# Transposing the normalised tiles of a gated state-space and MLP layer by VectorE blocks and DRAM transfers instead of on TensorE

## The diff under test

Of the 32 normalised tiles, tiles 0 to 3 and tile 16 are still transposed on TensorE. The other 27 go another way. VectorE transposes all 32 by 32 blocks of `xn` in one instruction (`to_blocks`), four transfers store the result to DRAM, 512 KB in pieces of 512 bytes, and one transfer loads it back into `xw` with the blocks exchanged (`load_whole`). ScalarE and VectorE then make the parts of `xT` from `xw` instead of from PSUM. TensorE's `transposes` of those tiles fall away, with the wait ahead of them.

In phase 1 `norm_apply` of these tiles moves from the middle of an iteration to its end, one tile further ahead in the numbering (`i + 3` at the end of iteration i, not `i + 2` in its middle). In phase 2 it moves from after `hid_lo` 1 to after `hid_lo` 0, ahead of `add_down` and `true_sum`, and TensorE's first `down` of a tile waits for the two halves of `add_down` one after the other. To make room in SBUF, `bv` has one buffer instead of two and `raw` five instead of seven; two weights are staged in a part of `hres` instead, and the loads of the MLP weights wait until those are used. The making of the parts of the MLP weights is moved to other places in the iteration. The tiles' order in `xn` is renumbered.

```
+SQ = 32
+BLOCKS = P // SQ
+PE_TILES = 4
...
+        xb = sb("xb", [P, KD * BLOCKS, P], F32)
+        xw = sb("xw", [P, KD, COLS], F32)
...
-        bv = sb("bv", [P, 2, COLS], F32, phase1)
-        raw = sb("raw", [P, 7, KD, DIM], F32, phase1)
+        bv = sb("bv", [P, COLS], F32, phase1)
+        raw = sb("raw", [P, 5, KD, DIM], F32, phase1)
...
+        x_dram = nc.dram_tensor("x_dram", (KD * BLOCKS, SQ, BLOCKS, P), F32, kind="Internal").ap()
...
+        def on_pe(n):
+
+            return n < PE_TILES or n == TILES
+
+        def on_pe_to(n):
+            return min(n + 1, PE_TILES) + (n >= TILES)
+
+        def moved_to(n):
+            return n + 1 - on_pe_to(n)
+
+        def x_rows(n, k):
+
+            if on_pe(n):
+                return xt_ps[:, k, :].rearrange("p (r a i) -> p r a i", a=BLOCKS, i=SQ)
+            return xw[:, k, :].rearrange("p (a r i) -> p r a i", a=BLOCKS, i=SQ)
+
+        def x_part(n, part, k):
+            return x_of(n)[:, part, k, :].rearrange("p (r a i) -> p r a i", a=BLOCKS, i=SQ)
+
         def state(i):
...
+            def store_blocks(n):
+
+                sp.wait_ge(xb_set, moved_to(n))
+                if moved_to(n) > 1:
+                    sp.wait_ge(xw_loaded, 16 * (moved_to(n) - 1))
+                for a in range(BLOCKS):
+                    sp.dma_start(x_dram[:, :, a, :].rearrange("n j x -> j n x"),
+                                 xb[a * SQ:(a + 1) * SQ, :, :]).then_inc(xb_stored, 16)
+
+            def load_whole(n):
+                sp.wait_ge(xb_stored, 16 * BLOCKS * moved_to(n))
+                if not on_pe(n - 1):
+                    sp.wait_ge(xlo_set, 2 * n)
+                sp.dma_start(xw[:, :, :], x_dram.rearrange("(k b) j a x -> (b j) k (a x)", k=KD)).then_inc(xw_loaded, 16)
...
             for i in range(TILES):
                 sp.wait_ge(bvcopy_set, i + 1)
-                sp.dma_start(bv_dram[i], bv[:, i % 2, :]).then_inc(bv_stored[i % 2], 16)
+                sp.dma_start(bv_dram[i], bv[:, :]).then_inc(bv_stored, 16)
+                if PE_TILES <= i + 3 < TILES:
+                    store_blocks(i + 3)
...
-            for j in range(LAST):
+            for j in range(TILES):
+                if j < LAST:
+                    store_blocks(TILES + j + 1)
+                if j > 0:
+                    store(j - 1)
+                if j < LAST:
+                    load_whole(TILES + j + 1)
                 if j + BV_AHEAD < TILES:
...
-                if i + 2 < TILES:
+                if i + 2 < PE_TILES:
                     transposes(i + 2)
...
-                    if m == 0:
-                        if j > 0:
-                            pe.wait_ge(out_set, 2 * j)
-                        else:
-                            pe.wait_ge(yt_added, 4)
+                    if m == 0 and j == 0:
+                        pe.wait_ge(yt_added, 4)
                     for r in range(GROUPS):
+                        if m == 0 and j > 0 and r % 2 == 0:
+
+                            pe.wait_ge(out_set, 2 * j - 1 + r // 2)
                         c = (r % 2) * STATES + (r // 2) * P
                         for n, (ws, hs) in enumerate(parts):
...
-                    if j < LAST:
-                        if j + 2 < TILES:
-                            pe.wait_ge(p_set, j + 3)
-                        else:
-                            pe.wait_ge(yt_added, 2 * j + 4)
-                        transposes(TILES + j + 1)
...
-                    act.wait_ge(xt_done, 2 * n + k + 1)
-                    act.activation(x_of(n)[:, HI, k, :], xt_ps[:, k, :], ACT.Copy).then_inc(xhi_set, 1)
+                    if on_pe(n):
+                        act.wait_ge(xt_done, KD * on_pe_to(n - 1) + k + 1)
+                    else:
+                        act.wait_ge(xw_loaded, 16 * moved_to(n))
...
-                if i >= 2:
-                    act.wait_ge(bv_stored[i % 2], 16 * (i // 2))
-                act.activation(bv[:, i % 2, :], s_bank, ACT.Copy).then_inc(bvcopy_set, 1)
+                if i > 0:
+                    act.wait_ge(bv_stored, 16 * i)
...
-                    dve.wait_ge(xt_done, 2 * n)
+                    if on_pe(n - 1):
+                        dve.wait_ge(xt_done, KD * on_pe_to(n - 1))
+                    else:
+                        dve.wait_ge(xb_set, moved_to(n - 1))
                 for r in range(GROUPS):
-                    last = dve.tensor_scalar(xn[:, r, :], hres[:, (n % TILES) * GROUPS + r, :],
+
+                    g, s = divmod(r, 2)
+                    last = dve.tensor_scalar(xn[:, 2 * s + g, :], hres[:, (n % TILES) * GROUPS + r, :],
                                              mv[:, slot, r, 0:1], rstd[:, slot, r:r + 1], ALU.subtract, ALU.mult)
                 last.then_inc(xn_set, 1)
+
+            def to_blocks(n):
+
+                dve.wait_ge(xn_set, n + 1)
+                if moved_to(n) > 1:
+                    dve.wait_ge(xb_stored, 16 * BLOCKS * (moved_to(n) - 1))
+                dve.transpose(xb[:, :, :].rearrange("p n (r i) -> p r n i", i=SQ),
+                              xn[:, :, :].rearrange("p r (n j) -> p r n j", j=SQ)).then_inc(xb_set, 1)
 
             def x_lo(n):
                 for k in range(KD):
                     dve.wait_ge(xhi_set, 2 * n + k + 1)
-                    dve.tensor_tensor(x_of(n)[:, LO, k, :], xt_ps[:, k, :], x_of(n)[:, HI, k, :].bitcast(F32),
+                    dve.tensor_tensor(x_part(n, LO, k), x_rows(n, k), x_part(n, HI, k).bitcast(F32),
                                       ALU.subtract).then_inc(xlo_set, 1)
 
...
+                if i + 2 < PE_TILES:
                     norm_apply(i + 2)
                 if i < LAST:
                     gate(i + 1, 0)
                 if i + 3 < TILES:
                     norm_stats(i + 3)
-                if FIRST_PIECE + FF_PARTS <= i < FIRST_PIECE + 2 * FF_PARTS:
-                    largest_lo(i - FIRST_PIECE - FF_PARTS)
+                if FIRST_PIECE <= i < FIRST_PIECE + FF_PARTS:
+                    ff_lo(i - FIRST_PIECE)
+                if i >= TILES - 3:
+
+                    for n in range(2):
+                        largest_lo(2 * (i - TILES + 3) + n)
                 if i < LAST:
                     v_lo(i + 1, 0)
                 if i + 2 <= LAG:
                     x_lo(i + 2)
-                if FIRST_PIECE <= i < FIRST_PIECE + FF_PARTS:
-                    ff_lo(i - FIRST_PIECE)
+                if PE_TILES <= i + 3 < TILES:
+                    norm_apply(i + 3)
+                    to_blocks(i + 3)
             dve.wait_ge(lomax_set, FF_PARTS)
             dve.tensor_reduce(lo_max[:, FF_PARTS:], lo_max[:, 0:FF_PARTS], mybir.AxisListType.X,
                               ALU.max).then_inc(lomax_set, 1)
...
+                    if m == 1 and j < LAST:
+                        norm_apply(TILES + j + 1)
+                        to_blocks(TILES + j + 1)
                     if m == 1 and j > 0:
                         add_down(j - 1)
-                    if m == 2 and j < LAST:
-                        if j + 2 < TILES:
-                            true_sum(j + 2, xt_ps[:, 0, :])
-                        norm_apply(TILES + j + 1)
+                    if m == 2 and j + 2 < TILES:
+                        true_sum(j + 2, xt_ps[:, 0, :])
```

More of the change, by code:

```diff
@@ L107, in build @@
         phase2.close()
+        x_dram = nc.dram_tensor("x_dram", (KD * BLOCKS, SQ, BLOCKS, P), F32, kind="Internal").ap()
         bv_dram = nc.dram_tensor("bv_dram", (TILES, P, COLS), F32, kind="Internal").ap()
         shared = hres[:, SHARED_TILES * GROUPS:STAGED_TILES * GROUPS, :].rearrange("p (n k) d -> p n k d", k=KD)
-        power_at = [shared[:, n] for n in range(4)] + [raw[:, n] for n in (2, 3, 4, 5, 6, 0, 1, 2, 3, 4, 5)]
+        power_at = [shared[:, n] for n in range(4)] + [raw[:, n] for n in (2, 3, 4, 0, 1, 2, 3, 4, 0, 2, 4)]
         flat = hres[:, STAGED_TILES * GROUPS:, :].rearrange("p b n -> p (b n)").bitcast(I32)
@@ L117, in build @@
         raw_dn = raw_ff[:, 4 * HIDDEN:].rearrange("p (k n) -> p k n", k=KH)
+        raw_b, raw_c = (hres[:, STAGED_TILES * GROUPS + n * KD:STAGED_TILES * GROUPS + (n + 1) * KD, :] for n in range(2))
         xt_ps = ctx.enter_context(nc.psum_tensor("xt_ps", [P, 2, COLS], F32))
@@ L127, in build @@
         warm_set = sem("warm_set")
-        bv_stored = [sem("bv_stored0"), sem("bv_stored1")]
+        xb_set = sem("xb_set")
+        xb_stored = sem("xb_stored")
+        xw_loaded = sem("xw_loaded")
+        bv_stored = sem("bv_stored")
         bv_loaded = [sem("bv_loaded0"), sem("bv_loaded1")]
@@ L218, in _, with load @@
         def _(sp):
-            def load(n, w, loaded):
-                sp.dma_start(raw[:, n, :, :], w.rearrange("(k p) n -> p k n", p=P)).then_inc(loaded, 16)
+            def load(into, w, loaded):
+                sp.dma_start(into, w.rearrange("(k p) n -> p k n", p=P)).then_inc(loaded, 16)
+            def store_blocks(n):
[10 more added lines that the diff above has]
```

(58 more changed lines are left out.)

## The program it belongs to

```
x: 16 x 512 token ids, W: 256 x 50257 float32
def _layernorm(x): return (x - mean) / sqrt(var + 1e-5)          # over the last axis, 256 wide

h = take(W.T, x, axis=0)                                         # 16 x 512 x 256
# attention stand-in: gated input, then a linear recurrence over the 512 steps
xn = _layernorm(h)
u  = gelu(xn @ W_u.T + b_u) * sigmoid(xn @ W_g.T + b_g)          # 256 -> 256
uB = u @ Bm.T
s_t = s_(t-1) @ A.T + uB_t ;  y_t = s_t @ Cm.T + D               # lax.scan, s_0 = 0
h  = h + y
# gated MLP with integer weights times 1/127
xn = _layernorm(h)
h  = h + (silu(xn @ wg.T) * (xn @ wu.T)) @ wd.T                  # 256 -> 768 -> 256
```

## Baseline

| | |
|---|---|
| median of three runs | 586.91 us (586.41 to 587.07) |
| profiled execution | 586.87 us, span 585.1 us |
| PE busy | 578.7 us, 99% |
| PEld busy | 521.1 us, 89% |
| DVE busy | 409.5 us, 70% |
| ACT busy | 245.9 us, 42% |
| POOL busy | 159.3 us, 27% |
| granted clock of TensorE | 0.9 or more in all 40 slices, 1.00 as the mean |
| DMA | 30.17 MB, mean 52 GB/s |
| chain that ended last | PE 95%, DVE 2%, ACT 1% |

### One profiled run, no edit

The page is one execution under the profiler, slowest core; times in us unless marked ns, Lnnn a source line. Parts: engine busy times, 40 slices in busy tenths (PEclk is TensorE's granted clock), DMA queues, the critical chain, the costliest instruction groups (busy, mean ns, idle before and its releaser), DMA issues.

```text
span 585.1 us, 9509 instructions
## 1 busy us (share of the span) xinstructions
PE 578.7 (99%) x3666; PEld 521.1 (89%) x3666; DVE 409.5 (70%) x863; ACT 245.9 (42%) x432; POOL 159.3 (27%) x200
## 2 busy tenths in 40 slices
PE   9999999999999999999999999999999999999997
PEld 7888899998999899898998998998998998998986
DVE  3877677777777535877777777777777777777755
ACT  4655465554544431344244244244244244244333
POOL 6788876757753600100000000000000000000000
PEclk9999999999999999999999999999999999999999
DMA  6262212222110020001101101101101101101102
GB/s 191 82 226 83 81 55 64 73 64 73 55 54 19 20 72 20 18 20 40 51 19 41 51 18 39 53 19 44 47 19 44 48 19 45 46 1 38 37 1 75
DMA packets 16288, 30.17 MB, mean 52 GB/s; under 512 B 2801, under 2 KB 5489, under 8 KB 16241
## 3 DMA queue, kind: packets, MB, share of 16 engines
q1 hardware_dynamic: 11808, 20.35, 10.1%
q0 software_dynamic: 3072, 8.39, 4.9%
q10 hardware_dynamic: 1360, 0.79, 0.5%
HBM read 16.94 MB, written 12.58 MB: 50 GB/s over the span
## 4 chain that ended last, share of the span: by engine, by line
PE 95%; DVE 2%; ACT 1%; issue 0%; POOL 0%; DVEq 0%; ACTq 0%; POOLq 0%
PE up_ps L545 30%; PE st_ps L573 15%; PE up_ps L394 14%; PE st_ps L412 8%; PE xt_ps L357 7%; PE xt_ps L348 5%; PE st_ps L357 3%; PE xt_ps L423 3%; PE st_ps L423 3%; PE st_ps L365 2%; PE up_ps L501 1%; PE up_ps L365 1%; PE up_ps L442 1%; DVE xn L839 0%; POOL rstd L290 0%
## 5 line engine op out<-in xcount | busy, mean ns | idle before, releaser
L545 PE MATMUL up_ps<-xT,w_ff 128*128 128x512 f32 x768 | 193.2, 394 | 0.0
L545 PEld LDWEIGHTS up_ps<-xT,w_ff 128*128 128x128 f32 x768 | 137.8, 188 | 25.3
L774 ACT ACTIVATE work<-up_ps 128x512 f32<-128x512 f32 x96 | 57.7, 601 | 176.8 <-PE up_ps L545 176.8
L1006 DVE TENSOR_TENSOR work<-up_ps,work 128x512 f32<-128x512 f32 x96 | 66.2, 690 | 75.8 <-ACT work L774 74.5
L288 POOL TENSOR_SCALAR var_eps<-mv 128x4 f32<-128x4 f32 x32 | 7.5, 233 | 350.8 <-DVE mv L815 350.7
L573 PEld LDWEIGHTS st_ps<-w_ff,hT 128*128 128x128 f32 x752 | 96.7, 188 | 4.2
L573 PE MATMUL st_ps<-w_ff,hT 128*128 128x256 f32 x752 | 98.8, 281 | 0.0
L394 PE MATMUL up_ps<-xT,w 128*128 128x512 f32 x336 | 84.2, 399 | 0.0
L394 PEld LDWEIGHTS up_ps<-xT,w 128*128 128x128 f32 x336 | 61.3, 188 | 12.8
L280 POOL DMA_INDIRECT hres<-table,idx x64 | 65.7, 1026 | 19.3 <-issue 17.4
L999 DVE TENSOR_TENSOR hT<-work,hT 128x512 fp32r<-128x512 f32 x96 | 65.7, 684 | 2.1 <-ACT hT L781 0.6
(11 more groups left out here) (96 smaller groups left out, 620.4 us busy)
## 6 DMA issues: line engine op xcount, KB each, us to landing
out<-hres SPq DMA_DIRECT2D x15, 512.0 KB, 2.8
bv_dram<-bv SPq DMA_DIRECT2D x16, 256.0 KB, 2.0
s_in<-bv_dram SPq DMA_DIRECT2D x16, 256.0 KB, 2.6
hres<-table,idx POOLq DMA_INDIRECT x64, 2.8
hres<-w_gate SPq DMA_DIRECT2D x1, 768.0 KB, 4.8
hres<-w_up SPq DMA_DIRECT2D x1, 768.0 KB, 7.2
hres<-w_down SPq DMA_DIRECT2D x1, 768.0 KB, 9.1
out<-hres SPq DMA_DIRECT2D x2, 256.0 KB, 2.0
```

Of the source, the lines that this page charges most:

```text
L545: mm = pe.matmul(up_ps[:, 2 * (m % 2) + side, :], w_gu[:, ws, k, c:c + P], xT[:, rs, k, :], start=n == 0, stop=n == KD * len(parts) - 1)
L774: act.activation(silu[:, m % 2, :], up_ps[:, 2 * (m % 2), :], ACT.Silu, scale=SCALE).then_inc(silu_set, 1)
L1006: dve.tensor_tensor(hid[:, m % 2, :], up_ps[:, 2 * (m % 2) + 1, :], silu[:, m % 2, :], ALU.mult).then_inc(hid_set, 1)
```

## A guess before measuring

TensorE, busy 99% of the span, was taken to bound both phases. About 3 us gained in phase 1 and 9 us in phase 2 gave about 12 us together: 575 us, 8 chances in 10 for 566 to 588 us.

## Measured

The kernel now needs 4.3% more time.

The changed kernel takes 612.4 us (609.92 to 613.82, four runs) against 586.66 us of the kernel before on the same chip: 4.3% slower, ratio 1.0426 (1.0411 to 1.0441). The profiled execution took 609.92 us, with a span of 607.9 us.

A forecast was written before the change was run, and what follows sets the result against it.

The forecast's parts named there:

- The sum of phase 1: Phase 1, VectorE: statistics, root, normalisations and block transposition would put x's low part at about 135.6 us, not 134.94.
- The chain to TensorE's product: Phase 1: VectorE's 4.5 us chain becomes second limit, some 0.3 us slack; 12 iterations gain 0.2 to 0.4 us each.
- The block transposition at 1.1 to 1.3 us: VectorE's new instruction on 1024 elements per partition, estimated at 1.1 to 1.3 us from a 512-wide operation's 0.69 us.
- The round trip of the blocks through DRAM: Phase 2: store and load of 512 KB each way, 7 to 8 us, about the time before x is needed.
- Phase 2, the passage over the tiles that runs the MLP, gains 9 us: Phase 2, 15 tiles: 11.9 us of TensorE's work saved, less about 3 us of stalls, gives 9 us.
- The strongest way to the other side: Block transposition 2.2 us or more, or round trip beyond 10 us: about 594 us; chance of slower by over 0.2%: 0.12.

## Review

### Why the prediction was wrong

I forecast 575 us, with 566 to 588 us as the range; the kernel takes 612.4 us against 586.66 us.

The main cause is a collision of VectorE and GpSimd in phase 1, the passage over the tiles that computes the recurrence within the chunks. The change puts the normalisations of a tile (four `tensor_scalar` of VectorE, from SBUF to SBUF) directly behind the inverse root of the variance that GpSimd delivers. At that moment GpSimd begins to add the vector D to another tile's rows, four additions in 2.98 us. The four normalisations take 3.08 us there instead of 1.39, and they stand on the loop that sets the iteration, which is 13.97 us long instead of 12.2. With the additions left out (and with them VectorE's wait for them), and all else in place, the normalisations took 1.48 us, the iteration 12.38 us and the kernel 590.62 us: 21.8 of the 25.7 us came back. With only phase 1 on the new way, the kernel took 607.16 us, 20.3 us more than before the change. No run kept the additions and avoided every collision: an exchange of additions and gathers in GpSimd's order moved the collision to the low part of x, and the kernel took 615.78 us.

The Trainium skill, page "SBUF — State Buffer", section "Who interferes with whom", gives a mechanism: VectorE and GpSimd share a pair of SBUF ports under an exclusive lock; `tensor_scalar` can run in a mode that takes the pair, and an operation of VectorE with two inputs in SBUF contends with reads of GpSimd. The traces agree in their times, though they don't show the ports or the mode: the normalisations took 3.08 us beside the additions and 1.39 us beside the gathers; and with the additions moved behind the gathers, the low part of x took 4.24 us from `xw`, the loaded tile in SBUF, where before the change it took 1.29 us from PSUM beside the same additions.

The steps of the prediction, one by one:

- *The sum of phase 1 took "four normalisations of 1.4 us together".* This is the step that failed. The 1.4 us were read where the normalisations then stood, beside gathers, and carried to a place where they meet additions of GpSimd. They measured 3.08 us; in the 11 tiles that were stretched that is about 11 x 1.69 = 18.6 us, nearly the 20.0 us that phase 1 lost. (It is an estimate: about 3 of the 20.0 us were lost at a lower TensorE clock behind the longest waits, and not every stretched microsecond reached the end.) The trace of the kernel before holds GpSimd's timeline too; the sum took nothing from it but the root's 1.1 us.
- *The chain to TensorE's product was seen as the second limit of phase 1, with 12.0 us or a little less for an iteration and 3 us to gain.* Right in kind. The gain of 3 us did not come. It was in fact a tighter loop than I had drawn: gate, statistics, root, normalisation, block transposition, low part of x, products, tanh, gate, closed by VectorE's order. Without the additions the iteration measured 12.38 us, later 12.13 and 12.02 us, against 12.19 us before, and phase 1 gained 1.9 us, of 9.5 us of TensorE's work taken away. In the longer iterations one more operation of GpSimd on this loop was stretched, the addition of the epsilon, 0.84 us instead of 0.23 beside a low part of an MLP weight on VectorE.
- *The block transposition at 1.1 to 1.3 us.* Right: 1.25 us.
- *The round trip of the blocks through DRAM at 7 to 8 us.* Right in eleven of phase 2's 15 tiles, 7.6 to 7.9 us; in the first four it was 8.5 to 8.8 us.
- *Phase 2, the passage over the tiles that runs the MLP, gains 9 us, with stalls of 0 to 0.5 us in each of 15 tiles, about 3 us in sum.* Wrong: phase 2 lost 2.9 us. The stalls were 10.0 us in sum: 2.67 us in the first tile, 1.2 to 1.3 us in three more, up to 0.67 us in the others. In ten tiles with a round trip of 7.6 to 7.9 us the forecast held in sign, and they took 21.4 to 21.8 us instead of 21.92; the first tile alone, with 7.4 us of TensorE's work to cover the round trip instead of 9.0, lost 2.4 us. And a stop costs more than its listed idle time: a tile of 22.65 us with a wait of 1.31 us leaves about 0.2 us over 21.92 - 0.79. With phase 2 alone on the new way a tile lost 1.00 us and saved 0.79 and the first one lost 2.9 us net, in part because after a wait of 1.97 us the granted clock was at 0.57 for a while; the kernel took 594.55 us, 7.3 us more than before. The round trip is the issue of four stores (1.85 us), their landing (2.4 us each), then a load (3.6 us), one after the other.
- *The strongest way to the other side was a block transposition of 2.2 us or a round trip beyond 10 us, each iteration then losing 1 us more than it saves.* Neither came. In its place came a stretched operation that was not in the change's own list.

Ruled out: that the new DRAM traffic stretches VectorE's accesses (in the kernel before, with GpSimd's order exchanged and no new transfer, the normalisations took 2.84 us and more, 3.15 us at most); and that a stretched normalisation costs its length wherever it stands (that kernel took 586.03 us against 587.29). The collision costs only where no idle time stands behind it. The runs also speak against the output's store on the same queue as what makes x late in phase 2. Issuing the load of x ahead of it gained nothing (596.6 us against 594.55), and the first tile, which has no output to store, had a round trip of 8.54 us. Left open: why the same round trip takes 7.6 us in some tiles and 8.5 to 9.2 us in others.

### What to carry to other kernels

When a change moves an instruction of VectorE, look at what GpSimd does at the new place: its duration beside a gather (1.39 us) says nothing of its duration beside additions (3.08 us). Moving an operand from PSUM to SBUF can have the same effect: the low part of x overlapped GpSimd's additions unharmed while x came from PSUM, and took 4.24 us instead of 1.25 once both inputs were in SBUF. And work taken from the engine that is always busy counts only down to the next loop: here that loop was 12.02 to 12.38 us long even with the additions left out, where 12.2 us were being used, so 0.79 us less of TensorE's work an iteration was worth almost nothing. Last, look at the first tile of a phase by itself: it had 7.4 us of other work to hide the round trip where a later one had 9.0, and lost 2.4 of the 2.9 us of phase 2.

### What the runs showed of the hardware

- Two `tensor_tensor` of 128 x 512, both inputs in SBUF, took 4.24 us instead of 1.25 beside four additions of GpSimd that lasted 2.78 us (the run with the additions behind the gathers), and the longest single one took 3.67 us instead of 0.68: the operation of VectorE waits for nearly the whole row of additions, and the additions are not slowed. Four `tensor_scalar` of 128 x 256 beside such additions took 3.08 us instead of 1.39, as long as the 2.98 us of the four additions: the two engines seem to take turns. A single addition of GpSimd on 128 x 4 values took 0.84 us instead of 0.23 beside a `tensor_tensor` of 128 x 768 with both inputs in SBUF.
- A transposition of 32 by 32 blocks over 128 x 1024 float32 took 1.245 us in every one of 27 cases.
- With phase 2 alone on the new way, TensorE's granted clock was 0.57 from 259 to 263 us after 1.97 us of idle time, and eight products took 3.44 us. In the changed kernel a wait of 2.67 us at 279.56 was followed by eight products in 2.17 us, and one of 1.48 us at 204.51 by a clock of 0.50 from 206.4 to 209.8 us. So the length of the idle time alone did not decide whether the clock fell.
